# Cross-attention scores on quarters of the array's output, turned by VectorE in blocks of 32

## The edit

The score matmuls put each batch on its own quarter of the output partitions, 32 keys at a time. The norm sums and the scores are turned by DVE, straight out of PSUM, in blocks of 32 x 32 into tokens on partitions (32 tokens of each batch, 8 such blocks along the free side). TensorE's six turns of a head and ACT's two copies are gone. The scaling by the norm reads SBUF. The mask lies in the new order of rows and is loaded later, and the turned probabilities are put back into token order as they leave PSUM. Some steps change places in the engines' lists.

```diff
-        maskx = at("maskx", c0 + 0.5, [P, 2, XS], F32)
-        sT = at("sT", 20, [P, 2, SEQ], F32)
+        maskx = at("maskx", 20, [P, NT, XS], F32)
...
+        def token_blocks(a, k):
+            return pT[:, a, k // 2].rearrange("p (b c) (q j) -> p c q b j", c=2, q=4)[:, k % 2]
+        def four_blocks(bank):
+            return ps[:, bank, :].rearrange("p (q b j) -> p q b j", q=4, b=B)
...
+            sp.wait_ge(v_ready, NI + 1)
+            for b in range(B):
+                sp.dma_start(maskx[32 * b:32 * (b + 1)], mask.rearrange("(n j) k -> j n k", j=32)
+                             ).then_inc(d_const, 16)
...
             def add_mask(h, j):
                 p = prob_of(j)
-                m = maskx[:].unsqueeze(1).broadcast_to([P, B, 2, XS])
                 pool.wait_ge(p_scaled, h + 1)
-                nc.gpsimd.tensor_tensor(p.rearrange("p (b c) k -> p b c k", b=B),
-                                        p.rearrange("p (b c) k -> p b c k", b=B), m, ALU.add).then_inc(p_masked, 1)
+                nc.gpsimd.tensor_tensor(p, p, maskx[:], ALU.add).then_inc(p_masked, 1)
...
-            def norm_row(g, j):
-                act.wait_ge(n_mm, XR * g + j + 1)
-                copy(nrow[:], ps[:, 3, 0:SEQ]).then_inc(n_row, 1)
-            def scores_copy(g, j):
-                act.wait_ge(sx_mm, XR * g + j + 1)
-                copy(sT[:].rearrange("p a k -> p (a k)"), ps[:, 2, :]).then_inc(st_sb, 1)
...
             def mean_square(g, j):
+                dve.wait_ge(n_mm, XR * g + j + 1)
+                nc.vector.transpose(nrow[:], ps[:, 3, 0:SEQ]).then_inc(n_tr, 1)
                 dve.wait_ge(n_tr, XR * g + j + 1)
-                sums = ps[:, 3, SEQ:].rearrange("p (c b e) -> p b c e", c=2, b=B)[:, :, :, 0]
...
+                sums = nrow[:].rearrange("p (n e) -> p n e", e=32)[:, :, 0]
+                nc.vector.tensor_scalar(small[:, 72:80], sums, 1.0 / XD, EPS, ALU.mult, ALU.add).then_inc(n_sb, 1)
+            def turn_scores(g, j):
+                dve.wait_ge(sx_mm, XR * g + j + 1)
+                nc.vector.transpose(prob[:, j // 2, :, j % 2, :].rearrange("p t (a i) -> p a t i", a=2),
+                                    ps[:, 2, :].rearrange("p (a t i) -> p a t i", a=2, t=NT)).then_inc(st_sb, 1)
             def scores_out(g, j):
-                dve.wait_ge(st_tr, XR * g + j + 1)
+                dve.wait_ge(st_sb, XR * g + j + 1)
                 dve.wait_ge(n_r, XR * g + j + 1)
-                tt(prob[:, j // 2, :, j % 2, :], heads(ps[:, 2, :], 8), over(small[:, 80:88], XS), ALU.mult
-                   ).then_inc(p_scaled, 1)
+                p = prob[:, j // 2, :, j % 2, :]
+                tt(p, p, over(small[:, 80:88], XS), ALU.mult).then_inc(p_scaled, 1)
...
             def norms_scores(g, j):
...
-                pe.wait_ge(p_scaled, h)
+                pe.wait_ge(st_sb, h)
...
-                for pair in range(2):
-                    for d in range(2):
-                        b = 2 * pair + d
-                        last = mm(ps[XS * d:XS * (d + 1), 2, pair * SEQ:(pair + 1) * SEQ],
-                                  keyc[:, b * XS:(b + 1) * XS], qT[:, j % 2, b * SEQ:(b + 1) * SEQ],
-                                  start=True, stop=True)
+                for a in range(2):
+                    for b in range(B):
+                        keys = slice(b * XS + 32 * a, b * XS + 32 * (a + 1))
+                        last = mm(ps[32 * b:32 * (b + 1), 2, a * SEQ:(a + 1) * SEQ], keyc[:, keys],
+                                  qT[:, j % 2, b * SEQ:(b + 1) * SEQ], start=True, stop=True)
                 last.then_inc(sx_mm, 1)
-            def turn_scores(g, j):
-                h = XR * g + j
-                pe.wait_ge(n_row, h + 1)
-                for c in range(2):
-                    last = turn(ps[:, 3, SEQ + c * P:SEQ + (c + 1) * P], nrow[:, c * P:(c + 1) * P])
-                last.then_inc(n_tr, 1)
-                pe.wait_ge(st_sb, h + 1)
-                natural_ = ps[:, 2, :].rearrange("p (a d c k) -> p a d c k", a=2, d=2, c=2)
-                for pair in range(2):
-                    for c in range(2):
-                        last = turn(natural_[:, pair, :, c, :], sT[:, pair, c * P:(c + 1) * P])
-                last.then_inc(st_tr, 1)
...
             def group(g):
+                queries(g, 1, 0)
                 turn_probs(g - 1, 1)
-                queries(g, 1, 0)
                 norms_scores(g, 0)
                 values_out(g - 1, 0)
                 values_out(g - 1, 1)
-                turn_scores(g, 0)
+                turn_probs(g - 1, 2)
                 queries(g, 1, 1)
-                turn_probs(g - 1, 2)
                 values_out(g - 1, 2)
                 values_out(g - 1, 3)
                 turn_probs(g - 1, 3)
+                norms_scores(g, 1)
                 queries(g, 2, 0)
-                norms_scores(g, 1)
                 outputs(g - 1, 0, 0)
-                turn_scores(g, 1)
```

More of the change, by code:

```diff
@@ L180, in decoder_layer @@
         wq_hi, wq_lo, wx_hi, wx_lo = map(sem, ("wq_hi", "wq_lo", "wx_hi", "wx_lo"))
-        q_mm, q_free, n_mm, n_row, n_tr, sx_mm = map(sem, ("q_mm", "q_free", "n_mm", "n_row", "n_tr", "sx_mm"))
-        st_sb, st_tr, key_sb = sem("st_sb"), sem("st_tr"), sem("key_sb")
+        q_mm, q_free, n_mm, n_tr, sx_mm = map(sem, ("q_mm", "q_free", "n_mm", "n_tr", "sx_mm"))
+        st_sb, key_sb = sem("st_sb"), sem("key_sb")
         n_sb, n_r, p_scaled, p_masked, p_max, p_sub, p_exp, p_sum, p_rec, p_norm = map(
@@ L193, in decoder_layer @@
         dve_passed = sem("dve_passed")
-        NCONST, NIDENT = 4, 4
+        NCONST, NIDENT = 3, 4
         NSTK = 24 * 16
@@ L301, in _ @@
             w_load(2)
-            for dst, src in ((ropes[:], rope), (maskx[:], mask.rearrange("(c p) k -> p c k", p=P)),
-                             (orders[:], order.partition_broadcast(P))):
+            for dst, src in ((ropes[:], rope), (orders[:], order.partition_broadcast(P))):
                 sp.dma_start(dst, src).then_inc(d_const, 16)
@@ L622, in first_attend @@
             def first_attend():
+                pool.wait_ge(d_const, 16 * (NCONST + B))
                 wq_low(4, 0)
@@ L895, in xt_high @@
                 act.wait_ge(xt_mm, 4 * g + k + 1)
-                copy(pT[:, 0, k // 2, 4 * (k % 2):4 * (k % 2) + 4, :], heads(ps[:, bank, :], 4)).then_inc(xt_hi, 1)
-            def norm_row(g, j):
-                act.wait_ge(n_mm, XR * g + j + 1)
-                copy(nrow[:], ps[:, 3, 0:SEQ]).then_inc(n_row, 1)
-            def scores_copy(g, j):
-                act.wait_ge(sx_mm, XR * g + j + 1)
-                copy(sT[:].rearrange("p a k -> p (a k)"), ps[:, 2, :]).then_inc(st_sb, 1)
+                copy(token_blocks(0, k), four_blocks(bank)).then_inc(xt_hi, 1)
             def keys_copy(g):
@@ L938, in first_group @@
                 q_parts(0, 1, 0)
-                norm_row(0, 0)
-                scores_copy(0, 0)
                 q_parts(0, 1, 1)
@@ L945, in first_group @@
                 exp_of(0, 0)
-                norm_row(0, 1)
-                scores_copy(0, 1)
                 q_parts(0, 2, 1)
@@ L953, in first_group @@
                 exp_of(0, 1)
-                norm_row(0, 2)
-                scores_copy(0, 2)
                 q_parts(0, 3, 1)
-                norm_row(0, 3)
-                scores_copy(0, 3)
                 exp_of(0, 2)
@@ L966, in group @@
                 q_parts(g, 0, 1)
-                xt_high(g - 1, 1)
                 exp_of(g - 1, 3)
                 q_parts(g, 1, 0)
-                norm_row(g, 0)
-                scores_copy(g, 0)
+                xt_high(g - 1, 1)
                 vw_high(g - 1, 0)
@@ L980, in group @@
                 q_parts(g, 2, 0)
-                norm_row(g, 1)
-                scores_copy(g, 1)
                 q_parts(g, 2, 1)
@@ L987, in group @@
                 q_parts(g, 3, 0)
-                norm_row(g, 2)
-                scores_copy(g, 2)
                 vw_high(g - 1, 6)
@@ L994, in group @@
                 q_parts(g, 3, 1)
-                norm_row(g, 3)
-                scores_copy(g, 3)
                 z_high(g)
@@ L1361, in mean_square @@
             def mean_square(g, j):
+                dve.wait_ge(n_mm, XR * g + j + 1)
+                nc.vector.transpose(nrow[:], ps[:, 3, 0:SEQ]).then_inc(n_tr, 1)
                 dve.wait_ge(n_tr, XR * g + j + 1)
-                sums = ps[:, 3, SEQ:].rearrange("p (c b e) -> p b c e", c=2, b=B)[:, :, :, 0]
-                nc.vector.tensor_scalar(small[:, 72:80].rearrange("p (b c) -> p b c", b=B), sums, 1.0 / XD, EPS,
-                                        ALU.mult, ALU.add).then_inc(n_sb, 1)
+                sums = nrow[:].rearrange("p (n e) -> p n e", e=32)[:, :, 0]
[4 more added lines that the diff above has]
+                                    ps[:, 2, :].rearrange("p (a t i) -> p a t i", a=2, t=NT)).then_inc(st_sb, 1)
             def scores_out(g, j):
-                dve.wait_ge(st_tr, XR * g + j + 1)
```

(36 more changed lines are left out.)

## What the kernel has to compute

```python
def rmsnorm(x, w, eps=EPS):
    xf = x.astype(jnp.float32)
    var = jnp.mean(xf * xf, axis=-1, keepdims=True)
    return w * (xf * jax.lax.rsqrt(var + eps)).astype(x.dtype)
...
q = (hidden_states @ q_proj_w.T).reshape(B, Q, 32, 128).transpose(0, 2, 1, 3)
k = (cross_attention_states @ k_proj_w.T).reshape(B, KV, 8, 128).transpose(0, 2, 1, 3)
v = (cross_attention_states @ v_proj_w.T).reshape(B, KV, 8, 128).transpose(0, 2, 1, 3)
q = rmsnorm(q, q_norm_w)
k = jnp.repeat(k, 4, axis=1)
v = jnp.repeat(v, 4, axis=1)
k = rmsnorm(k, k_norm_w)
scores = jnp.einsum('bhqd,bhkd->bhqk', q, k) * scale + attention_mask
attn = jax.nn.softmax(scores.astype(jnp.float32), axis=-1).astype(q.dtype)
out = jnp.einsum('bhqk,bhkd->bhqd', attn, v)
out = out.transpose(0, 2, 1, 3).reshape(B, Q, 32 * 128)
return out @ o_proj_w.T
```

## The kernel as it stood

| | before |
|---|---|
| time, median of 3 runs | 747.13 us (746.55 to 747.27) |
| profiled execution, its time / span | 747.16 us / 745.2 us |
| mean granted TensorE clock | 0.996 of full speed |
| TensorE matmul busy | 718.4 us (96%) |
| DVE busy | 485.2 us (65%) |
| ACT busy | 440.5 us (59%) |
| POOL busy | 346.2 us (46%) |

### Its profile

The page is one execution under the profiler, slowest core; times in us unless marked ns, Lnnn a source line. Parts: engine busy times, 40 slices in busy tenths (PEclk is TensorE's granted clock), DMA queues, the critical chain, the costliest instruction groups (busy, mean ns, idle before and its releaser), DMA issues.

```text
span 745.2 us, 13319 instructions
## 1 busy us (share of the span) xinstructions
PE 718.4 (96%) x4760; PEld 524.1 (70%) x4760; DVE 485.2 (65%) x837; ACT 440.5 (59%) x828; POOL 346.2 (46%) x339
## 2 busy tenths in 40 slices
PE   5999999999999999999999999999999999999995
PEld 4978875555555687667777777777777777676873
DVE  4877778877787572556665567465665664758736
ACT  4871117777778675465476456465754674765626
POOL 0811103343103451774665755747557656474602
PEclk9999999999999999999999999999999999999998
DMA  8515981092941113210111211201101002000002
GB/s 331 203 32 96 171 137 58 2 152 41 151 120 38 30 56 115 61 55 15 57 42 28 56 42 33 65 14 52 46 28 42 28 14 83 18 1 0 1 1 113
DMA packets 23624, 48.97 MB, mean 66 GB/s; under 512 B 4682, under 2 KB 5450, under 8 KB 22986
## 3 DMA queue, kind: packets, MB, share of 16 engines
q1 hardware_dynamic: 23582, 48.40, 26.3%
HBM read 33.02 MB, written 2.10 MB: 47 GB/s over the span
## 4 chain that ended last, share of the span: by engine, by line
PE 82%; DVE 9%; POOL 3%; ACT 3%; issue 2%; DMA 1%; SPq 0%; POOLq 0%; DVEq 0%; ACTq 0%
PE ps L1640 33%; PE ps L1977 10%; PE ps L1644 9%; PE ps L1966 6%; PE ps L1828 4%; PE ps L1924 4%; PE ps L1779 4%; PE ps L1808 3%; PE ps L1918 2%; PE ps L1785 2%; PE ps L1814 2%; PE ps L2138 2%; POOL small L531 1%; PE ps L1661 1%; DMA kvraw<-in_wkT 1%
## 5 line engine op out<-in xcount | busy, mean ns | idle before, releaser
L1640 PE MATMUL ps<-x1T,wqs 128*128 128x512 f32 x768 | 190.1, 396 | 1.4 <-DVE x1T L1320 1.4
L1640 PEld LDWEIGHTS ps<-x1T,wqs 128*128 128x128 f32 x768 | 140.5, 188 | 30.3 <-DVE x1T L1320 1.7
L891 ACT ACTIVATE sq<-ps 128x512 f32<-128x512 f32 x64 | 38.2, 597 | 97.4 <-PE ps L1640 97.2
L1265 DVE TENSOR_REDUCE small<-ps 128x4 f32<-128x1024 f32 x64 | 78.2, 1224 | 9.7 <-PE ps L1785 9.0
L761 ACT ACTIVATE pt<-ps 128x512 f32<-128x512 f32 x128 | 69.5, 595 | 22.2 <-PE ps L1814 21.5
L1640 PE MATMUL ps<-ws,xs 128*128 128x512 f32 x276 | 65.3, 393 | 0.9 <-DVE ws L1164 0.9
L531 POOL TENSOR_TENSOR small<-small,mhalf 128x8 f32<-128x8 f32 x32 | 52.5, 1642 | 15.3 <-DVE small L1364 15.3
L1640 PEld LDWEIGHTS ps<-ws,xs 128*128 128x128 f32 x276 | 51.1, 188 | 11.6 <-DVE ws L1164 1.3
L537 POOL TENSOR_TENSOR prob<-prob,maskx 128x512 f32<-128x512 f32 x32 | 41.4, 1293 | 32.2 <-DVE prob L1370 32.2
L422 POOL TENSOR_TENSOR wqs<-wqraw,wqs 128x512 fp32r<-128x512 f32 x32 | 41.9, 1318 | 28.1 <-DVE wqs L1120 28.1
L547 POOL TENSOR_TENSOR prob<-prob,small 128x512 f32<-128x512 f32 x32 | 34.7, 1085 | 43.4 <-DVE small L1383 43.3
(11 more groups left out here) (186 smaller groups left out, 1450.5 us busy)
## 6 DMA issues: line engine op xcount, KB each, us to landing
stk<-cpt SPq DMA_DIRECT2D x96, 128.0 KB, 5.4
wqraw<-in_wqT SPq DMA_DIRECT2D x32, 256.0 KB, 2.7
wxraw<-in_woT SPq DMA_DIRECT2D x32, 256.0 KB, 2.6
wraw<-in_wqkv SPq DMA_DIRECT2D x3, 1024.0 KB, 13.2
kvraw<-in_wvT SPq DMA_DIRECT2D x2, 1024.0 KB, 11.7
xraw<-in_xT SPq DMA_DIRECT2D x8, 256.0 KB, 5.8
xres<-in_x SPq DMA_DIRECT2D x8, 256.0 KB, 2.6
out_y<-fout SPq DMA_DIRECT2D x8, 256.0 KB, 2.0
```

Of the source, the lines that this page charges most:

```text
L891: nc.scalar.activation(sq[:, j % 2, sl], ps[:, nh, :], ACT.Square)
L1265: nc.vector.tensor_reduce(heads(top_of(i, c), 2), ps[:, 2 * c:2 * c + 2, :].rearrange("p r (j k) -> p r j k", j=2), AX.X, ALU.max).then_in ...
L1640: last = mm(dst, left(a, k), right(b, k), start=at_ == 0, stop=at_ == len(n) - 1)
```

## A guess before measuring

The prediction took TensorE to bound the kernel where the change acts: removing its turns saves 48 us, 747 to 699 us, with score matmuls unchanged, and 8 us given back for late DVE makes 707 us, range 695 to 728.

## Timing with the edit

The kernel now needs 1.3% more time.

| | changed | before, same chips |
|---|---|---|
| time, median | 758.5 us (754.57 to 763.72, 6 runs) | 747.47 us (6 runs) |
| ratio to before, 95% interval | 1.0126 (1.0082 to 1.017) | |
| profiled execution, its time / span | 754.57 us / 752.8 us | 747.16 us / 745.2 us |
| mean granted clock of the profiled execution | 0.987 | 0.996 |

The kernel became slower by 1.3%.

The account below looks back on a forecast made before the run.

Parts of the forecast that it names:

- the forecast of 707 us: Whole kernel: predicted time after the change, range 695 to 728 us; chance of faster 0.90.
- TensorE bounds the stretch, so what leaves its stream leaves the time as long as no other engine becomes the limit.: Between 370 and 640 us: TensorE busy 268.93 of 270 us, so work leaving it should leave the time.
- Six turns a head are about 1.5 us, 48 us in all.: TensorE's four score and two norm-row turns in each of 32 heads: removing them saves 1.5 us a head, 48 us.
- The full gain: Whole kernel, before anything is given back: 747 to 699 us from the removed turns.
- Quarters cost the score matmuls nothing.: TensorE's score matmuls, doubled in number: two rounds of quarters again about 0.93 us a head, no change.
- DVE's turns cost 0.69 us and half of that.: DVE's added 512-column and 256-column turns out of PSUM: 0.69 us and half of that, 1.05 us a head.
- An in-order DVE will free banks late at times: give back 8 us.: DVE near 80% full would answer POOL and free banks late at times; 8 us of the gain given back.
- a DVE at 80%: DVE's load with the added turns and a head of near 10.3 us: from 60% to near 80%.
- On the other side, a turn at two or three times an ordinary pass would give about 760 us.: Costly 32-block turn: DVE's chain with POOL sets heads over 12 us, about 760 us; chance of slower 0.07.

## Looking back

### Why the prediction was wrong

**The main cause of the slowdown** is a place in DVE's list. The last two output sums of a group stand behind the scaling of the fourth head's scores, which waits for POOL; TensorE needs the bank that they free for the next turn (transposition) of probabilities. In the kernel before they were done 0.4 us ahead of need, after the change 2.1 us late, in each of six groups: 12.7 us, and a lower clock after some of these waits. The sums stood there before too. What the change did was to start the scaling 1.6 us later against TensorE's list (DVE's row sum of the third head moved behind the turns of the fourth, and POOL's division and power follow it) and to make it 1.0 us longer (1.70 instead of 0.69 us: it now reads SBUF and waits for a POOL instruction). Moving the two sums ahead of the scaling, with nothing else changed, took the time from 754.6 to 735.6 us (lowest runs), from 1.3% slower than before to 1.8% faster.

For the forecast of 707 us another step weighs more. Of the 47 us up to the 754.6 us of the profiled run, some 29 us are the price of the removed turns, 13 us more idle time than was given back, and 7 us the clock; the cheaper score products take 5 us off, and 3 to 4 us are not assigned.

**"TensorE bounds the stretch, so what leaves its stream leaves the time as long as no other engine becomes the limit."** Right as a start: 268.93 of 270 us were busy. But the condition was read as an engine's total work. DVE came to 191 of 270 us, far from its limit, and still held TensorE up.

**"Six turns a head are about 1.5 us, 48 us in all."** Wrong, the first mis-sized term and the largest. It took two records for one turn; four f32 matmuls do leave eight records, but a turn leaves one. The rows that it used said so: 60 us hold five heads, and their ten records of row turns are two a head, for two turns. The rest of the error is the modelled length of a record, 0.27 us, where the turns of a burst follow each other by 0.1 us. The kernel before shows 0.57 us from the first of six turns to the next product, 18 us in 32 heads, and making the turns twice added 19 us. The full gain was never 48 us.

**"Quarters cost the score matmuls nothing."** Right: norm sums and scores together take 1.43 instead of 1.58 us where values or queries follow them, an estimated 5 us less in 32 heads.

**"DVE's turns cost 0.69 us and half of that."** Right: 0.70 and 0.44 us. Not foreseen was what happens to the steps behind them, which now read SBUF instead of PSUM: the scaling went from a mean of 692 to 966 ns over all 32 heads, the small step from 0.16 to 0.61 us.

**"An in-order DVE will free banks late at times: give back 8 us."** The mechanism was right, and it is the second mis-sized term. TensorE's idle time grew by 21.4 us (26.8 to 48.2 us), of which 12.7 us are the turn waiting for the sums, and the mean granted clock fell from 0.996 to 0.987, about 7 us over 750 us. The account: 19 and 5 us off, 21 and 7 us on, leaves 4 us longer; the span grew by 7.6 us, and the last 3 to 4 us are not assigned. The prediction looked for lateness in a DVE at 80%; it came at 71%, from one step that waits ahead of two that TensorE needs.

**"On the other side, a turn at two or three times an ordinary pass would give about 760 us."** Near the measured 758.5 us by number, but not by cause: the turn runs at the speed of an ordinary pass.

Mending the order did not bring the whole gain of 24 us (19 us for the turns, 5 us for the scores). The kernel with the sums moved still has some 8 us more waits than before in this stretch, above all turns that wait for DVE's low parts of the probabilities turned before (5.2 against 1.9 us) and products that wait for ACT's copy of the first group's queries (2.5 us), and a clock of 0.993. The change also moved steps of TensorE's own list; no run puts these back alone, so where these waits come from stays open.

### What to carry to other kernels

Before work is moved from a full engine to one with room, look up which releases of the receiving engine come just in time: here 0.4 us of slack stood behind a list at 60% busy. A step that frees a bank for the bounding engine belongs ahead of a step that waits for a third engine. And price removed instructions by the distance between the starts around them, not by the busy time of their records: that distance was 0.57 us a head where the count of records, with a cut for overlap, said 1.5 us.

### What the runs showed of the hardware

Two steps of DVE waited for POOL's running instruction once they read SBUF; another did not. From the changed kernel's timeline, the small step that scales the norm sums (L1342) and a row maximum (L1357), each with the POOL instruction under way:

```profile
457.23 1.30 POOL L431 TENSOR_TENSOR wqs<-wqraw,wqs 128x512 fp32r<-128x512 f32 x1
457.26 1.29 DVE L1342 TENSOR_SCALAR small<-nrow 128x8 f32<-128x8 f32 x1
463.98 1.29 POOL L431 TENSOR_TENSOR wxs<-wxraw,wxs 128x512 fp32r<-128x512 f32 x1
464.06 0.69 DVE L1357 TENSOR_REDUCE small<-prob 128x8 f32<-128x512 f32 x1 [1.40 <-POOL prob L545]
```

The small step ended at 458.55 us, POOL's instruction at 458.53 us. In 28 of the 32 heads POOL was at work when the small step started, and each time the step ended 0.03 us behind POOL's instruction, after 0.18 to 1.30 us. The row maximum, a reduction out of SBUF, took its 0.69 us inside POOL's 1.29 us. The scaling that started at 472.58 us took 1.70 us across POOL's instruction that ended at 473.73 us, and POOL's next one, of 128x256, took 1.18 us where the kernel before shows 0.74 us. Read from PSUM, in the kernel with the norm row left there, the small step took 0.17 us in all 32 heads. The Trainium skill, "SBUF — State Buffer", section "Who interferes with whom", states that a DVE instruction with two SBUF inputs contends with a GpSimd instruction that reads SBUF, that `tensor_scalar`, where its operands meet the conditions, can enter a two-port mode and contend as well, and that the one issued second blocks fully; the rows of the scaling and of the small step agree with it.

Some of TensorE's waits were followed by half the clock. Windows of 2 us in the changed kernel, with the columns of the window above (length; busy PE, PEld, DVE, ACT, POOL; granted clock; DMA share, GB/s):

```profile
626.00:628.00 2.00, 0.00 (x0) 0.00 (x0) 1.95 (x3) 1.00 (x2) 2.00 (x3) 0.97 0.38 104
628.00:630.00 2.00, 2.00 (x7) 1.81 (x8) 0.22 (x1) 0.60 (x1) 0.56 (x1) 0.50 0.07 27
630.00:632.00 2.00, 2.00 (x7) 1.59 (x7) 1.07 (x2) 0.00 (x0) 0.85 (x1) 0.68 0.00 0
632.00:634.00 2.00, 2.00 (x13) 1.64 (x12) 0.00 (x0) 1.01 (x3) 1.44 (x2) 1.00 0.00 0
```

TensorE is idle for 2 us, then runs at a granted clock of 0.50, the lower level of 1.2 GHz, and is back at 2.4 GHz by 632 us. In this run three of the six waits of 2.1 us were followed by such a stretch (groups 1, 2 and 6), and so was the 2.5 us wait of the first group's queries. The other three were not: behind the wait at 473.4 us the granted clock stayed at 1.00. From the turn behind the wait to the next turn it was 7.5 us in group 2 and 6.0 us in group 3, so a stretch at 1.2 GHz cost 1.5 us here. The clock also differs between runs of the kernel before, whose trace has no such waits in this stretch: on one chip they took, among others, 746.4 us at 0.997 and 755.8 us at 0.983.
